# Shared expert's tiles ahead of the expert lists, results added to the output by indirect transfers

## The edit

The pipeline of stage B takes the 64 shared tiles first. Each finished shared tile (x1 + shared) is stored to the output. The 208 list tiles follow; GpSimd's indirect transfer of a result adds to the output's rows (`compute_op=ALU.add`) instead of writing to `routed`, which is gone, with its loads and its additions on GpSimd. The output has 128 spare rows for the padding.
As the three results of a token land on one row, they must not be in flight at once: at the first slot of an expert, and at each spare slot, GpSimd waits for the three transfers before it; otherwise up to four are in flight. The gate is applied by VectorE in the product of gate and up instead of by ScalarE in the result. A list row holds one tag instead of 16 (273 floats instead of 288). List tiles are loaded five ahead into eight buffers that lie, with eight result buffers, over the first 20 tiles of X1. All eight ring slots are loaded after the padding of the lists.

```diff
-TAG, GATE = D, D + E
-ROW = D + 2 * E
+TAG, GATE = D, D + 1
+ROW = D + 1 + E
...
+AHEAD = 5
+BUFS = 8
+REUSED = 20
+IN_FLIGHT = 4
+EARLY_STORES = TILES - 8 - 3
...
-            return "list" if 0 <= j + lag < SLOTS else "shared" if SLOTS <= j + lag < SLOTS + TILES else None
+            return "shared" if 0 <= j + lag < TILES else "list" if TILES <= j + lag < TOTAL else None
...
+            for e in range(RING):
+                wait(sp, s_w, 16 * e)
+                sp.dma_start(ring[:, e].bitcast(F32), split_w[e]).then_inc(s_w, 16)
...
+                if isinstance(m, int) and m < BUFS:
+                    sp.wait_ge(s_store[0], 16 * EARLY_STORES)
+                else:
+                    slot, listed = (v if isinstance(v, int) else sp.to_reg(v) for v in (j - BUFS + 1, m - BUFS + 1))
+                    sp.wait_ge(s_const, 16 * CONSTS)
+                    sp.wait_ge(s_tx, slot)
+                    sp.wait_ge(s_hid, slot)
+                    sp.wait_ge(s_dest, listed)
+                sp.dma_start(xl[u][:], lists[bass.ds(row, P), :]).then_inc(s_xl[u], 16)
...
+            def store(t, u):
+                wait_alone(sp, s_fin, t + 1)
+                stored = s_store[1 if isinstance(t, int) and t >= EARLY_STORES else 0]
+                sp.dma_start(out[bass.ds(t + 0, 1)].squeeze(0), X1[:, bass.ds(t + 0, 1)].squeeze(1)).then_inc(stored, 16)
...
+            def behind_last_expert(j, u, r):
+                m = j - TILES
+                first = pool.value_load(table[0:1, 4, bass.ds(m, 1)], min_val=0, max_val=1)
+                back = [d for d in range(1, IN_FLIGHT) if not (isinstance(m, int) and m < d)]
+                landed = [pool.to_reg(16 * (r + (u - d) // BUFS - TILES // BUFS + 1) + 16 * first) for d in back]
+                pool.wait_ge(s_const, 16 * CONSTS)
+                for d, value in zip(back, landed):
+                    pool.wait_ge(s_ys[(u - d) % BUFS], value)
...
+            def scatter_y(j, u, r):
+                m = j - TILES
+                if isinstance(m, int) and m == 0:
+                    pool.wait_ge(s_store[0], 16 * EARLY_STORES)
+                    pool.wait_ge(s_store[1], 16 * (TILES - EARLY_STORES))
...
+                if not (isinstance(m, int) and m < IN_FLIGHT):
+                    wait_alone(pool, s_ys[(u - IN_FLIGHT) % BUFS], 16 * (r + (u - IN_FLIGHT) // BUFS - TILES // BUFS + 2))
+                if not (isinstance(m, int) and m == 0):
+                    behind_last_expert(j, u, r)
+                wait_alone(pool, s_y, m + 1)
+                wait(pool, s_dest, m + 1)
                 nc.gpsimd.indirect_dma_start(
-                    out=routed, out_offset=bass.IndirectOffsetOnAxis(ap=dest[u][:, 0:1], axis=0),
-                    in_=ysb[u % 4][:], in_offset=None, bounds_check=TOKENS * TOP - 1,
-                    oob_is_err=False).then_inc(s_ys[u % 4], 16)
-
-            def add_routed(t, u, r0):
-
-                pool.wait_ge(s_yl[u % 4], 16 * r0 + 16)
-                for k in range(1, TOP):
...
+                    out=rows, out_offset=bass.IndirectOffsetOnAxis(ap=dest[u][:, 0:1], axis=0),
+                    in_=ysb[u][:], in_offset=None, compute_op=ALU.add).then_inc(s_ys[u], 16)
...
             def result(j, u, r):
                 act.wait_ge(s_dn, j + 1)
...
+                wait(act, s_ys[u], 16 * (r - TILES // BUFS + 1))
+                nc.scalar.activation(ysb[u][:], p_y[u % 2][:, 0:D], ACT.Copy).then_inc(s_y, 1)
...
+            nc.vector.tensor_scalar(ej[:, 7], ej[:, 0], float(E), None, ALU.is_equal)
...
+            nc.vector.tensor_tensor(tv[:, 4], ej[:, 3], ej[:, 7], ALU.max)
...
+            def take_dest(j, u, r):
+
+                wait_alone(dve, s_xl[u], 16 * (r - TILES // BUFS + 1))
+                wait(dve, s_ys[u], 16 * (r - TILES // BUFS + 1))
+                nc.vector.tensor_copy(dest[u][:], xl[u][:, TAG:GATE]).then_inc(s_dest, 1)
...
+                    ins = nc.vector.scalar_tensor_tensor(hid[:, u % 2], p_gu[u % 2][:, FF:WIDE],
+                                                         xl[u][:, bass.ds(e + GATE, 1)], gate[:, u % 2],
+                                                         ALU.mult, ALU.mult)
```

More of the change, by code:

```diff
@@ L56 @@
 EARLY = 4
+VALUES = 5
+AHEAD = 5
[3 more added lines that the diff above has]
+EARLY_STORES = TILES - 8 - 3
 C_ID, C_LOW = 0, P
@@ L81, in constants @@
     c[:, C_BASE:C_BASE + E] = np.arange(E) * REGION
-    c[:, C_TAG:C_TAG + GS] = TOP * (P * np.arange(GS)[None, :] + p[:, None]) - 1
+    c[:, C_TAG:C_TAG + GS] = P * np.arange(GS)[None, :] + p[:, None]
     c[:, C_TILE:C_TILE + 2] = P * np.arange(2)[None, :] + p[:, None]
-    c[:, C_PAD + TAG:C_PAD + GATE] = NO_ROW
+    c[:, C_PAD + TAG] = TOKENS + p
     c[:, C_ONE:C_ONE + E] = 1.0
@@ L116, in build @@
         split_w = nc.dram_tensor("split_w", [E, P, 2, WX], F32).ap()
-        routed = nc.dram_tensor("routed", [TOKENS * TOP, D], F32).ap()
-        routed_t = routed.rearrange("(t p k) d -> t p (k d)", p=P, k=TOP)
+        rows = out.rearrange("t p d -> (t p) d")
+        x1_at = nc.sbuf_base + -nc.sbuf_base % 32
         X1 = sb("X1", [P, TILES, D], F32)
@@ L126, in build @@
         shared = sb("shared", [P, 2, WX], F32R)
-        table = sb("table", [1, 4, 2 * P], I32)
+        table = sb("table", [1, VALUES, 2 * P], I32)
         counts_i = sb("counts_i", [1, E], I32)
@@ L158, in build @@
         taken = sb("taken", [P, GS, E], BF16)
-        tag1 = sb("tag1", [P, GS, E], F32)
-        tag2 = sb("tag2", [P, GS, E], F32)
         sel = sb("sel", [P, GS, E], F32)
@@ L187, in build @@
         x2 = [in_slot(3, i * GS * ROW, GS, ROW) for i in range(2)]
+        x2 += [in_slot(-1, i * GS * ROW, GS, ROW) for i in range(2)]
         onehot, selpos = (in_slot(3, 2 * GS * ROW + i * GS * TOP * E, GS * TOP, E).rearrange("p (j k) e -> p j k e", j=GS)
@@ L198, in build @@
         ej = sb("ej", [P, 8, 2], F32)
-        tv = sb("tv", [P, 4, 2], F32)
+        tv = sb("tv", [P, VALUES, 2], F32)
         tmp3 = sb("tmp3", [P, 2, E], F32)
[L203 to L207, removed]
+        xs = [sb(f"xs_{i}", [P, D], F32) for i in range(4)]
+        dest = [sb(f"dest_{i}", [P, 1], I32) for i in range(BUFS)]
         xTh = sb("xTh", [P, 2, KD, P], F32R)
@@ L210, in build @@
         gate = sb("gate", [P, 2, FF], F32)
-        x2_at.append(nc.sbuf_base + -nc.sbuf_base % 32)
+        hid = sb("hid", [P, 2, FF], F32)
         hTh = sb("hTh", [P, 2, KF, P], F32R)
         hTl = sb("hTl", [P, 2, KF, P], F32R)
[L214 to L220, removed]
+        row_floats = ROW + -ROW % 8
+        xl = [nc.alloc_sbuf_tensor_at(f"xl_{i}", [P, ROW], F32, offset=x1_at + 4 * row_floats * i) for i in range(BUFS)]
+        ysb = [nc.alloc_sbuf_tensor_at(f"ysb_{i}", [P, D], F32, offset=x1_at + 4 * (row_floats * BUFS + D * i))
+               for i in range(BUFS)]
+        assert row_floats * BUFS + D * BUFS <= REUSED * D
         bank = [ctx.enter_context(nc.psum_tensor(f"bank{i}", [P, 512], F32)) for i in range(8)]
@@ L271, in build @@
         s_pad = [sem(f"padded_{i}") for i in ("sp", "act")]
-        s_xl = [sem(f"list_tile_loaded{i}") for i in range(4)]
+        s_xl = [sem(f"list_tile_loaded{i}") for i in range(BUFS)]
         s_w = sem("expert_weights_loaded")
@@ L286, in build @@
         s_dest = sem("dest_ready")
-        s_ys = [sem(f"result_scattered{i}") for i in range(4)]
-        s_yl = [sem(f"routed_loaded{i}") for i in range(4)]
-        s_acc = sem("routed_added")
+        s_ys = [sem(f"result_added{i}") for i in range(BUFS)]
         s_fin = sem("tile_finished")
-        s_store = sem("stored")
+        s_store = [sem(f"stored{i}") for i in range(2)]
         CONSTS = 7
@@ L344, in stages, with unrolled @@
             each_group(eng, step)
-        DRAIN = 3
+        DRAIN = 4
+        TOTAL = TILES + SLOTS
         def each_tile(eng, body):
[L351 to L354, removed]
+            def unrolled(first, last):
+                for j in range(first, last):
+                    body(j, j % 8, j // 8, True)
+            unrolled(0, 8)
+            with eng.Fori(1, TILES // 8 - 1) as i:
                 for u in range(8):
[L356 to L359, removed]
+                    body(8 * i + u, u, i, False)
+            unrolled(TILES - 8, TILES + 8)
+            with eng.Fori(TILES // 8 + 1, TOTAL // 8 - 1) as i:
                 for u in range(8):
-                    body(8 * i + u, u, 2 * i + u // 4, False)
-            for j in range(total - 8, total + DRAIN):
-                body(j, j % 8, j // 4, False)
+                    body(8 * i + u, u, i, True)
+            unrolled(TOTAL - 8, TOTAL + DRAIN)
         def kind(j, in_b, lag):
@@ L368, in kind, with moved @@
                 return "list" if in_b else "shared"
-            return "list" if 0 <= j + lag < SLOTS else "shared" if SLOTS <= j + lag < SLOTS + TILES else None
+            return "shared" if 0 <= j + lag < TILES else "list" if TILES <= j + lag < TOTAL else None
+        def moved(j, u, r, lag):
```

(153 more changed lines are left out.)

1 line of the change is left out of this document (removed).

## What the kernel has to compute

```python
x = x + gnn(layernorm(x), adj, W, a)                     # x1, [64, 128, 256]
h = layernorm(x)                                         # 8192 tokens
shared_out = swiglu(h @ shared_gate_up.T) @ shared_down.T
affinity = sigmoid(h @ gate_w.T)                         # [8192, 16]
_, sel = top_k(affinity + expert_bias, 3)
gating = sel_aff / (sel_aff.sum(-1) + 1e-9)
expert_out = swiglu(h @ expert_gate_up[e].T) @ expert_down[e].T
routed_out = sum over the 3 chosen e of gating * expert_out
return x + shared_out + routed_out
```

## The kernel as it stood

| | before |
|---|---|
| median of 3 runs | 1093.72 us (1093.6 to 1096.16) |
| the profiled execution: its time | 1096.05 us |
| its span in the profile | 1094.4 us |
| PE busy | 917.1 us, 84% |
| DVE / ACT / POOL busy | 625.7 / 577.8 / 599.5 us |
| chain that ended last, by engine | PE 60%, POOL 15%, DMA 10%, issue 8%, DVE 5% |
| mean granted TensorE clock | 0.899 |

### Profiler output for the unedited kernel

How to read it: one execution, slowest core, us unless ns; L and a number is a source line. 1 busy time by engine, 2 the same in 40 slices (tenths; PEclk the granted TensorE clock), 3 DMA queues, 4 the chain that set the end, 5 groups by cost and what they waited for, 6 DMA issues and landing times.

```text
span 1094.4 us, 27002 instructions
## 1 busy us (share of the span) xinstructions
PE 917.1 (84%) x5661; PEld 804.7 (74%) x5662; DVE 625.7 (57%) x2159; ACT 577.8 (53%) x1571; POOL 599.5 (55%) x981
## 2 busy tenths in 40 slices
PE   2557877667640799999999999999799998999996
PEld 2457766566530578888888888887688887888885
DVE  3379898698843334444444444443344444778885
ACT  3467666567520345555555555554355555555553
POOL 2217878777877235545554554454345454666564
PEclk9886777778755799999999999999999999999998
DMA  7836757575785643333354333335724331777775
GB/s 261 287 136 241 252 210 269 195 263 218 276 289 200 250 159 111 108 110 108 109 168 165 110 107 112 107 111 200 249 89 155 101 111 65 197 206 208 204 205 152
DMA packets 80575, 193.54 MB, mean 177 GB/s; under 512 B 14094, under 2 KB 51598, under 8 KB 76432
## 3 DMA queue, kind: packets, MB, share of 16 engines
q1 hardware_dynamic: 57872, 129.95, 37.2%
q0 software_dynamic: 21504, 61.90, 15.6%
q10 hardware_dynamic: 1152, 1.18, 0.3%
HBM read 103.43 MB, written 91.64 MB: 178 GB/s over the span
## 4 chain that ended last, share of the span: by engine, by line
PE 60%; POOL 15%; DMA 10%; issue 8%; DVE 5%; SPq 1%; ACT 0%; POOLq 0%; DVEq 0%
PE bank L1182 16%; PE bank L1181 16%; PE bank L1180 16%; POOL lists L505 14%; PE bank L1198 5%; PE bank L1162 5%; DMA X<-in_x 4%; DMA ring<-split_w 4%; DMA xs<-lists 2%; POOL X L514 1%; DVE st L828 1%; DVE ring L737 0%; DVE st L764 0%; PE bank L1136 0%; DVE ring L929 0%
## 5 line engine op out<-in xcount | busy, mean ns | idle before, releaser
L530 POOL DMA_INDIRECT routed<-ysb,dest x208 | 204.0, 981 | 272.8 <-issue 229.5
L677 ACT ACTIVATE hTh<-bank 128x256 fp32r<-128x256 f32 x272 | 104.7, 385 | 263.2 <-PE bank L1198 261.9
L1013 DVE TENSOR_TENSOR hTl<-bank,hTh 128x256 fp32r<-128x256 f32 x272 | 115.4, 424 | 214.6 <-ACT hTh L677 212.2
L1180 PE MATMUL bank<-ring,xTh 128*128 x416 | 183.5, 441 | 1.9 <-issue 1.7
L1007 DVE TENSOR_TENSOR xTl<-bank,xTh 128x256 fp32r<-128x256 f32 x272 | 114.9, 422 | 122.7 <-ACT xTh L672 119.1
L1182 PE MATMUL bank<-ring,xTh 128*128 x416 | 167.7, 403 | 0.0
L1181 PE MATMUL bank<-ring,xTl 128*128 x416 | 166.8, 401 | 0.0
L672 ACT ACTIVATE xTh<-bank 128x256 fp32r<-128x256 f32 x272 | 104.8, 385 | 103.2 <-PE bank L1162 102.9
L1180 PE MATMUL bank<-ring,hTh 128*128 x416 | 135.0, 324 | 0.0
L541 POOL TENSOR_TENSOR ring<-ring 128x256 f32<-128x256 f32 x128 | 99.1, 776 | 64.8 <-DMA ring<-routed 59.7
L1162 PE MATMUL bank<-cs,xs 128*128 128x128 f32 x544 | 105.2, 275 | 31.6 <-DMA xs<-lists 31.5
(11 more groups left out here) (152 smaller groups left out, 1978.6 us busy)
## 6 DMA issues: line engine op xcount, KB each, us to landing
xs<-lists SPq DMA_DIRECT2D x208, 144.0 KB
split_w<-ring SPq DMA_DIRECT2D x16, 1536.0 KB, 6.6
ring<-split_w SPq DMA_DIRECT2D x16, 1536.0 KB, 7.1
ring<-routed SPq DMA_DIRECT2D x64, 384.0 KB, 3.8
ring<-in_weights SPq DMA_DIRECT2D x17, 768.0 KB
X<-in_x POOLq DMA_DIRECT2D x16, 512.0 KB, 4.9
out<-X SPq DMA_DIRECT2D x64, 128.0 KB, 3.6
routed<-ysb,dest POOLq DMA_INDIRECT x208, 2.4
```

Source lines behind the costliest of these rows:

```text
L530: nc.gpsimd.indirect_dma_start(out=routed, out_offset=bass.IndirectOffsetOnAxis(ap=dest[u][:, 0:1], axis=0), in_=ysb[u % 4][:], in_offset= ...
L677: nc.scalar.activation(hTh[:, u % 2].rearrange("p k t -> p (k t)"), p_hT[u % 2][:, 0:FF], ACT.Copy).then_inc(s_hh, 1)
L1013: nc.vector.tensor_tensor(hTl[:, u % 2].rearrange("p k t -> p (k t)"), p_hT[u % 2][:, 0:FF], hTh[:, u % 2].rearrange("p k t -> p (k t)").b ...
L1180: nc.tensor.matmul(dst, xh, wh, start=first, stop=False)
```

## Measured

The kernel needs nearly the same time, 0.47% more.

The changed kernel takes 1099.39 us (median of 7 runs, 1096.73 to 1102.68) against 1093.72 us before (median of 7 as well): a ratio of 1.0047, 95% interval 1.0028 to 1.0066, so 0.3 to 0.7% slower. The profiled execution has a span of 1098.1 us against 1094.4.

What follows compares the result with a forecast made beforehand. TensorE was taken to bound the kernel from 410 us on, at 2.54 us a tile. Seams were to win 26 us and the end lose 13: 1094 - 26 + 13 = 1081, stated as 1080 us, 1062 to 1097 in 8 cases of 10.

Steps and rivals of the forecast that it cites:

- TensorE bounds the kernel at 2.54 us a tile: From 410 us on: TensorE always busy, 16 matmuls a tile; the change wins only at the seams, can lose at the end.
- The start: 345 to 390 us: about 10 us won by starting behind the tables, 4 by shared tiles not waiting for weights.
- The vanished drain: Switch from list to shared tiles: it costs 6.6 us before, and the turned order has no drain there: -7 us.
- the hole: 770 to 800 us before: 9.2 us lost as one queue loads weights and tiles; loading five ahead wins half, -5 us.
- within an expert four in flight hide it: Transfers within one expert's list: four in flight hide the landing of an adding transfer.
- The end: About 8 spare slots last, each waiting for the one before: 9 us, or 13 if adding lands half a microsecond later.
- That sum: Waiting slot at the end: 0.98 us issue, 2.4 us landing and the wake-up, 3.7 us for a plain scatter.
- The way to the other side: Adding lands after 5 us or more: spare slots cost 30 or more, short experts stall, about 1100 us; slower given 0.17.

## Looking back

### Why the prediction was wrong

The forecast was 1080 us, 1062 to 1097; the kernel takes 1099.4 us, 0.5% more than before. The main cause: results are now added to shared rows, so a transfer must wait until the earlier ones have landed at each list's first slot (a slot is a tile of 128 list rows) and at each spare slot (those beyond the last list, which work on padding). In a version that adds to separate rows, these waits cost 30 us (1099.7 us with them, 1069.4 without). That is more than the 21 us by which the version without them beats the kernel before (1090.8 us beside it).

- That TensorE bounds the kernel at 2.54 us a tile and only the seams count was right: 16 matmuls still take that long.
- The start was forecast to win 14 us, 10 by starting behind the tables and 4 by not waiting for the experts' weights. It won 17 by 390 us, where TensorE has done 108 more matmuls than before, and 2 more by 410 us.
- The vanished drain between list and shared tiles (TensorE waiting while the last results land) was forecast at -7 us; it was 6.6 us of lost time before, and from 500 to 700 us, where the tiles now change, TensorE is busy throughout.
- The step that failed is the hole, the time that TensorE loses at the short lists. Five tiles loaded ahead instead of three "should win half: -5", and waits were counted only at the spare slots; those at the lists' first slots stood at nothing, as "within an expert four in flight hide it". TensorE lost 13 us there before and loses 26 now: +13 instead of -5, an error of 18 us. Nine of the 16 lists have a single slot, eight of them only padding, so the lists' first slots come in a row there. Four in flight do hide the landing in a long list (TensorE is busy throughout from 600 to 700 us), but that says nothing of a list of one slot. With additions to separate rows and no waits TensorE lost 8 us in this stretch, 5 less than before, so the -5 came out once the waits were gone (what won it wasn't tried alone), and the waits put 18 us on top. In the whole time, taking away the waits at the first slots, after those at the spare slots, brought that version from 1086.9 to 1069.4 us.
- The end was forecast at +13 us, with eight spare slots and about half a microsecond more for the landing of an adding transfer. It is +16 (24.1 us behind the last matmul instead of 7.7), with five spare slots and the one-slot list ahead of them. The mechanism was right, but that the size came near is in part luck, as the terms were off both ways: six waits instead of eight, a landing longer by 1.4 us instead of 0.5, and 4.3 to 4.6 us a slot instead of 4.2. That sum took the issue and the landing one after the other, while the landing is counted from the start of the issue; a plain write with the same waits takes 3.16 us a slot, not 3.7. And about 3 of the 16 us have nothing to do with the waits: without them the program still ended 10.5 us behind the last matmul, which the sum left out.
- Together: -19 - 7 + 13 + 16 = +3 us, against a measured +5.7 us between the medians and +3.7 us between the spans of the two profiled executions.
- The way to the other side that was named (landing after 5 us or more, so 30 us or more at the spare slots, short lists stalling, about 1100 us) has the right stall. That it has the time too is in part luck, as it put 30 us at the end where 16 were measured. Its condition was too strict: 3.8 us in the median was enough, as a slot's 4.5 us already exceed TensorE's 2.54.
- The wait reached TensorE by VectorE's program order, which the forecast didn't look at. VectorE's copy of a slot's row numbers waited for the transfer eight slots back, ahead of the next tile's low part, which is an input of TensorE's product. With that copy three tiles later and all else unchanged, TensorE lost 12 us in the hole instead of 26 and the kernel took 1085.3 us, 0.6% less than the kernel before the change.
- That the waits can't just be dropped where rows meet: the Trainium skill, DMA: Bandwidth & Descriptors, section Rules for kernel authors, says that an accumulating transfer reads its destination and writes it later, and that another write landing in between is lost, so the earlier transfer's semaphore must be waited for. No run here shows a lost addition, as every one that adds keeps the order where rows are shared.

### What to carry to other kernels

When plain writes and a later sum are replaced by additions in place, count the transfers that must wait for their predecessor, in the data at hand: runs of short or empty lists and spare slots, where nothing hides the wait. Each costs the landing, counted from the start of the issue, and the wake-up, less the pace of the bounding engine (here 4.5 - 2.54, about 2 us, and more beside a load of weights). Then look where that wait stands in each engine's program: moved behind the work that the bounding engine needs, it was largely hidden by the next long list, and the same change became a gain of 0.6%.

### What the runs showed of the hardware

An adding indirect transfer of 128 rows of 1 KB costs 1.56 us of GpSimd and lands after 3.8 us in the median, where the plain write takes 0.97 and 2.4 us at the same place in the same program. The Trainium skill, DMA: Bandwidth & Descriptors, section Anatomy of one DMA, gives about 2.0 us and the bytes at 436 GB/s for a transfer that GpSimd issues. By that an estimate for 131 KB is 2.3 us, which the plain write's median agrees with and the adding one's exceeds by 1.5 us.

Less expected was how long either form takes beside a weight load of 1.5 MB. Adding transfers issued at 891.74, 910.03, 918.90, 925.09 and 962.30 us took 8.08, 7.95, 5.28, 6.12 and 7.88 us to land. A weight load was issued next to each, at 892.53, 908.89, 916.71, 923.40 and 962.99 us. Plain writes fare alike. In the run that only writes, the chain of waits has these, with weight loads issued at 911.77, 918.96 and 925.89 us:

```profile
911.75 6.80 DMA out<-ysb,dest
...
919.48 6.34 DMA out<-ysb,dest
...
926.73 6.59 DMA out<-ysb,dest
```

In the kernel before, too, a plain write took up to 7.1 us. So the transfers that had to be waited for were slowest just where short lists call for new weights, and what the waits cost in the hole includes that. No run has the waits without the loads, so their share isn't shown.
